# Routed experts in blocks of 256 slots, with one expert's weights held on chip

### What does this kernel compute?

```python
h_s = _experts_mlp(u, g_shared, W1_s, b1_s, W2_s, b2_s).sum(axis=-2)   # 2 shared experts
scores = jax.nn.sigmoid(u @ centroids)
gpk, i_topk = jax.lax.top_k(scores, K)                                 # K = 2 of E_R = 8
gk = gpk / scores.sum(axis=-1, keepdims=True)
routed_all = _experts_mlp(u, g_routed, W1_r, b1_r, W2_r, b2_r)         # 1024 -> 4096 -> gelu -> 1024
routed_topk = jnp.take_along_axis(routed_all, i_topk[..., None], axis=2)
h_r = (gk[..., None] * routed_topk).sum(axis=-2)
return u + h_s + h_r
```

### What does the change do?

A block has 256 slots, so `NB` becomes 23 by the same bound. The ring of the routed stage goes; each of the 16 chunks has a slot of its own (`wsl`), eight in `XR` and eight in `BIG`. Where a block has the expert of the block before, 104 of the 128 row indices are pushed past a bound, and the gather leaves those rows out; 24 rows are fetched in any case. A chunk's gather waits for the block before to have used that slot. Since `BIG` is wanted, the sums are stored to `base_d` and loaded back behind the last block. The first matmuls move 256 columns instead of 512; PSUM banks are fixed; one store per block takes both halves.

```diff
-BT = 512
+BT = 256
 NB = (2 * NTOK + NER * (BT - 1)) // BT
...
+        def wsl(j):
+
+            o = (6, 7, 4, 5, 0, 1, 2, 3)[j % 8] * 2048
+            return (XR[:, o:o + 2048] if j < 8 else
+                    BIG[:, (j - 8) * 2048:(j - 7) * 2048]).bitcast(BF16)
...
+            WB, SK = OH1[:, 0:NB], OH1[:, 32:32 + NB]
...
+            tsc(WB, EB, 1024.0, None, ALU.mult).then_inc(sem["dve"], up("dve"))
+            tto(SK[:, 1:NB], EB[:, 1:NB], EB[:, 0:NB - 1],
+                ALU.is_equal).then_inc(sem["dve"], up("dve"))
...
+            stt(WB[:, 1:NB], SK[:, 1:NB], TAB[:, T_SKIP:T_SKIP + 1], WB[:, 1:NB],
+                ALU.mult, ALU.add).then_inc(sem["dve"], up("dve"))
...
                     for dg in range(G):
                         last = tensor.matmul(
-                            ps[bank(b, 0, hd % 4)][:, :],
-                            ring[c % RING][:, dg * 512 + hd % 4 * 128:
-                                           dg * 512 + hd % 4 * 128 + 128],
+                            ps[hd % 4][:, 0:BT],
+                            wsl(j)[:, dg * 512 + hd % 4 * 128:
+                                   dg * 512 + hd % 4 * 128 + 128],
                             xT(b)[:, dg * BT:(dg + 1) * BT],
                             start=(dg == 0), stop=(dg == G - 1))
...
-                            for tgl in range(4):
+                            for tgl in range(2):
                                 last = tensor.matmul(
-                                    ps[bank(b, 1 - dmh, tgl)][:, :],
-                                    hb[:, hd * BT + tgl * 128:
-                                       hd * BT + (tgl + 1) * 128],
-                                    ring[c % RING][:, hc * 512:(hc + 1) * 512],
+                                    ps[4 + dmh * 2 + tgl][:, :],
+                                    hbr[:, hd * BT + tgl * 128:
+                                        hd * BT + (tgl + 1) * 128],
+                                    wsl(j)[:, hc * 512:(hc + 1) * 512],
                                     start=(hd == 0), stop=(hd == NH - 1))
...
+                for j in range(16):
+                    if b:
+                        gpsimd.wait_ge(sem["pe"], at("pe", "used", b - 1, j))
+                    elif j < 4:
+                        gpsimd.wait_ge(sem["pe"], at(
+                            "pe", "chunk", held[(4, 5, 2, 3)[j]]))
+                    elif j == 4:
+                        gpsimd.wait_ge(sem["pe"], at(
+                            "pe", "mm2s", NM - 1, 3, NTG - 1, 1))
+                    elif j % 2 == 0 and j >= 8:
+                        gpsimd.wait_ge(sem[f"ev{(j - 8) // 2}"],
+                                       at(f"ev{(j - 8) // 2}", 0))
                     gpsimd.indirect_dma_start(
...
+                        out=wsl(j), out_offset=None,
+                        in_=dr["WR1" if j < 8 else "WR2"][:, :],
                         in_offset=bass.IndirectOffsetOnAxis(
...
+                            ap=WIX[:, b * 8 + j % 8:b * 8 + j % 8 + 1], axis=0),
+                        bounds_check=limit, oob_is_err=False).then_inc(
+                            sem[f"w{j}"], up16(f"w{j}", b))
...
+                        sync.dma_start(out=base_d[tg * 128:(tg + 1) * 128, :],
+                                       in_=otile(tg)).then_inc(
+                            sem[f"ev{tg // 4}"], up16(f"ev{tg // 4}", 0))
             ystore(sync, NB - 1)
...
+            for tg in range(NTG):
+                sync.dma_start(out=otile(tg),
+                               in_=base_d[tg * 128:(tg + 1) * 128, :]).then_inc(
+                    sem[f"bl{tg // 4}"], up16(f"bl{tg // 4}", 0))
...
+    p = np.arange(128)
+    tab[:, T_SKIP] = np.where((p % 8 == 0) | ((p % 4 == 0) & (p % 64 < 32)),
+                              0.0, float(NER * 1024))
```

More of the change, by code:

```diff
@@ L39 @@
 CH0 = (0, 20, 36)
-NSC = 52
 T_IOTA, T_RST, T_KBT = 0, 8, 136
@@ L45 @@
 T_PIDX = T_CHP + 8
+T_SKIP = T_PIDX + 1
 T_M8 = T_PIDX + 8
@@ L139, in emit_program @@
     k_d = nc.dram_tensor("kd", [NG, 255, 8], F32, kind="Internal")
+    base_d = nc.dram_tensor("based", [TC, D], F32, kind="Internal")
     yd_d = nc.dram_tensor("ydd", [NB * BT, D], F32, kind="Internal")
@@ L175, in emit_program @@
                "yg0", "yg1", "yg2", "yg3", "out")
+        ct.add(*[f"w{j}" for j in range(16)], *[f"ev{i}" for i in range(4)],
+               *[f"bl{i}" for i in range(4)])
         ct.add(*[f"x{i}" for i in range(8)], *[f"t{i}" for i in range(TRING)])
@@ L322, in xs, with yst @@
             return SSb[:, j % 4 * 512:(j % 4 + 1) * 512].bitcast(BF16)
-        def xT(b):
[L325 to L335, removed]
+        def wsl(j):
+            o = (6, 7, 4, 5, 0, 1, 2, 3)[j % 8] * 2048
+            return (XR[:, o:o + 2048] if j < 8 else
+                    BIG[:, (j - 8) * 2048:(j - 7) * 2048]).bitcast(BF16)
+        hbr = MXS[:, 0:4096].bitcast(BF16)
+        def xT(b):
+            return MXS[:, 4096 + b % 2 * 1024:5120 + b % 2 * 1024].bitcast(BF16)
+        rows_sb = MXS[:, 6144:7168].bitcast(BF16)
+        def yst(b, dmh, tgl):
+            o = b % 2 * 2048 + tgl * 1024 + dmh * 512
+            return WBUF[:, o:o + 512]
         def b1t(b):
@@ L341, in b2t @@
             return SSb[:, b % 2 * 1024:(b % 2 + 1) * 1024]
-        def bank(b, s, i):
-            return (b + s) % 2 * 4 + i
         def ygt(tg, k):
@@ L353, in emit_program @@
         DCH = [(m, q, j) for m in range(NM) for q in range(4) for j in range(4)]
-        RCH = [(b, j) for b in range(NB) for j in range(16)]
         before, held = {}, {}
-        for n in ([CH0[m] + q * 4 + j for m, q, j in DCH]
-                  + list(range(NSC, NSC + len(RCH)))):
+        for n in [CH0[m] + q * 4 + j for m, q, j in DCH]:
             before[n] = held.get(n % RING)
@@ L718, in vec @@
             EB = RK[:, 0:NB]
-            CMP = OH1[:, 0:8 * NB].rearrange("p (b e) -> p b e", e=8)
+            CMP = COEF[:, 256:256 + 8 * NB].rearrange("p (b e) -> p b e", e=8)
             own()
@@ L734, in vec @@
                 [128, NB]), ALU.mult, ALU.add).then_inc(sem["dve"], up("dve"))
-            stt(WIX.rearrange("p (b c) -> p b c", c=8),
-                EB.unsqueeze(2).broadcast_to([128, NB, 8]), 1024.0,
+            WB, SK = OH1[:, 0:NB], OH1[:, 32:32 + NB]
+            own()
+            tsc(WB, EB, 1024.0, None, ALU.mult).then_inc(sem["dve"], up("dve"))
+            tto(SK[:, 1:NB], EB[:, 1:NB], EB[:, 0:NB - 1],
+                ALU.is_equal).then_inc(sem["dve"], up("dve"))
+            own()
+            stt(WB[:, 1:NB], SK[:, 1:NB], TAB[:, T_SKIP:T_SKIP + 1], WB[:, 1:NB],
+                ALU.mult, ALU.add).then_inc(sem["dve"], up("dve"))
+            own()
+            tto(WIX.rearrange("p (b c) -> p b c", c=8),
+                WB.unsqueeze(2).broadcast_to([128, NB, 8]),
                 TAB[:, T_CHP:T_CHP + 8].unsqueeze(1).broadcast_to([128, NB, 8]),
-                ALU.mult, ALU.add).then_inc(sem["dve"], up("dve", "wix"))
+                ALU.add).then_inc(sem["dve"], up("dve", "wix"))
             for m in range(1, NM):
@@ L748, in rows_in @@
                         [:, :, tgl * 128:(tgl + 1) * 128],
-                        psb[bank(b, 0, tgl)].rearrange("p (dg t) -> p dg t",
-                                                       t=128),
+                        psb[tgl].rearrange("p (dg t) -> p dg t", t=128),
                         cv8(2).unsqueeze(2).broadcast_to([128, G, 128]),
@@ L755, in vec @@
             for b in range(NB):
+                vector.wait_ge(sem[f"b12_{b % 2}"], at(f"b12_{b % 2}", b))
+                if b >= 2:
+                    vector.wait_ge(sem[f"yst{b % 2}"], at(f"yst{b % 2}", b - 2))
                 for dmh in range(2):
@@ L758, in vec @@
                         rows_in(b + 1)
[L759 to L764, removed]
                     vector.wait_ge(sem["pe"], at("pe", "mm2r", b, dmh))
-                    for tgl in range(4):
-                        tto(yst(dmh, tgl), ps[bank(b, 1 - dmh, tgl)][:, :],
+                    for tgl in range(2):
+                        tto(yst(b, dmh, tgl), ps[4 + dmh * 2 + tgl][:, :],
                             b2t(b)[:, dmh * 512:(dmh + 1) * 512],
@@ L773, in vec @@
             for tg in range(NTG):
+                if tg % 4 == 0:
+                    vector.wait_ge(sem[f"bl{tg // 4}"], at(f"bl{tg // 4}", 0))
                 vector.wait_ge(sem[f"yg{tg % 4}"], at(f"yg{tg % 4}", tg))
@@ L956, in act @@
                     scalar.wait_ge(sem["pe"], at("pe", "mm1r", b, hd))
-                    fn(hb[:, hd * BT:(hd + 1) * BT],
-                       ps[bank(b, 0, hd % 4)][:, :], AF.Gelu,
+                    fn(hbr[:, hd * BT:(hd + 1) * BT],
+                       ps[hd % 4][:, 0:BT], AF.Gelu,
                        bias=b1t(b)[:, hd:hd + 1]).then_inc(
@@ L1129, in rows_in @@
                 tensor.wait_ge(sem["rows"], at("rows", b))
[L1130 to L1133, removed]
+                for tgl in range(2):
```

(95 more changed lines are left out.)

### What did one profiled run look like?

How to read it: one execution, slowest core, us unless ns; L and a number is a source line. 1 busy time by engine, 2 the same in 40 slices (tenths; PEclk the granted TensorE clock), 3 DMA queues, 4 the chain that set the end, 5 groups by cost and what they waited for, 6 DMA issues and landing times.

```text
span 4187.7 us, 46527 instructions; the slowest of 8 cores (4182.1 to 4187.7 us)
## 1 busy us (share of the span) xinstructions
PE 3768.5 (90%) x17479; PEld 2134.2 (51%) x17764; DVE 904.4 (22%) x1694; ACT 823.7 (20%) x1392; POOL 454.3 (11%) x467
## 2 busy tenths in 40 slices
PE   0899999479997569999999999999999999999991
PEld 0899999434444544444444444444444444444440
DVE  6333333241224522222222200000000000000004
ACT  3211111232111221111111122222221111111220
POOL 0000000030001221000000011111111111111103
PEclk9999999999998579999999999999999999999995
DMA  8455667646210054222222299999999999999987
GB/s 238 106 131 127 129 128 125 145 125 164 32 17 21 23 128 101 41 41 41 41 41 42 41 168 176 181 184 185 182 183 183 182 186 182 183 183 183 183 149 251
DMA packets 119739, 539.40 MB, mean 129 GB/s; under 512 B 12402, under 2 KB 14050, under 8 KB 80740
## 3 DMA queue, kind: packets, MB, share of 16 engines
q0 software_dynamic: 56400, 352.59, 48.8%
q1 hardware_dynamic: 62836, 183.68, 15.9%
q10 hardware_dynamic: 288, 0.13, 0.0%
HBM read 769.02 MB, written 69.33 MB: 200 GB/s over the span
## 4 chain that ended last, share of the span: by engine, by line
PE 88%; DVE 4%; DMA 4%; issue 2%; ACT 1%; SPq 0%; POOL 0%; DVEq 0%; ACTq 0%; POOLq 0%
PE ps L1154 20%; PE ps L1185 20%; PE ps L1070 16%; PE ps L1035 15%; PE ps L997 11%; PE ps L977 3%; PE ps L1002 2%; DMA SSb<-x 1%; DMA XR<-ydd,IDX 1%; PE ps L1090 1%; DMA BIG<-xpr 1%; PE ps L1135 1%; DVE SSb L429 1%; ACT STAT L787 1%; DVE MXS L369 1%
## 5 line engine op out<-in xcount | busy, mean ns | idle before, releaser
L787 ACT ACTIVATE XR<-ps,STAT 128x512 bf16<-128x512 f32 x480 | 329.9, 687 | 1360.2 <-PE ps L1154 1360.2
L1154 PE MATMUL ps<-MXS,XR 128*128 128x512 bf16 x2514 | 555.4, 380 | 6.6 <-DVE MXS L369 4.2
L1185 PE MATMUL ps<-XR 128*128 128x512 bf16 x2506 | 554.6, 379 | 2.8
L997 PEld LDWEIGHTS ps<-XR,MXS 128*128 128x128 f32 x2048 | 502.2, 336 | 0.0
L1070 PE MATMUL ps<-XR 128*128 128x512 bf16 x2259 | 496.4, 379 | 2.4
L997 PE MATMUL ps<-XR,MXS 128*128 128x16 f32 x2048 | 489.5, 389 | 0.0
L369 DVE TENSOR_TENSOR BIG<-ps,BIG 128x512 f32<-128x512 f32 x384 | 265.4, 691 | 1017.7 <-PE ps L1070 1016.6
L787 ACT ACTIVATE XR<-ps,BIA 128x512 bf16<-128x512 f32 x384 | 263.6, 686 | 956.1 <-PE ps L1035 956.0
L1154 PEld LDWEIGHTS ps<-MXS,XR 128*128 128x128 bf16 x2560 | 250.8, 98 | 307.0 <-issue 6.2
L1185 PEld LDWEIGHTS ps<-XR 128*128 128x128 bf16 x2560 | 250.1, 98 | 299.9
L1035 PE MATMUL ps<-MXS,XR 128*128 128x512 bf16 x1756 | 387.8, 380 | 13.8 <-DVE IDX L372 12.0
(11 more groups left out here) (123 smaller groups left out, 1985.1 us busy)
## 6 DMA issues: line engine op xcount, KB each, us to landing
MXS<-kd SPq DMA_DIRECT2D x128, 512.0 KB, 4.8
XR<-WS POOLq DMA_DIRECT2D x32, 1024.0 KB, 9.3
WBUF<-WS POOLq DMA_DIRECT2D x16, 1024.0 KB, 13.1
SSb<-x SPq DMA_DIRECT2D x32, 512.0 KB, 3.7
xdd<-STAT SPq DMA_DIRECT2D x15, 1024.0 KB, 32.3
MXS<-xdd SPq DMA_DIRECT2D x15, 1024.0 KB, 57.6
ydd<-MXS SPq DMA_DIRECT2D x15, 1024.0 KB, 32.4
ydd<-STAT SPq DMA_DIRECT2D x15, 1024.0 KB, 31.3
```

Source lines behind the costliest of these rows:

```text
L787: return scalar.activation(out, in0, func, bias=bias, scale=scale, accum_out=acc)
L997: last = tensor.matmul(yv[:, d, :], tv[:, d, :], uv[:, d, :], start=(d == 0), stop=False)
L1154: last = tensor.matmul(ps[bank(b, 0, hd % 4)][:, :], ring[c % RING][:, dg * 512 + hd % 4 * 128: dg * 512 + hd % 4 * 128 + 128], xT(b)[:, d ...
L1185: last = tensor.matmul(ps[bank(b, 1 - dmh, tgl)][:, :], hb[:, hd * BT + tgl * 128: hd * BT + (tgl + 1) * 128], ring[c % RING][:, hc * 512: ...
```

### How long did it take before?

| | before |
|---|---|
| time, median of 3 runs | 4202.61 us |
| profiled execution, its time | 4189.34 us |
| its span, slowest core | 4187.7 us |
| TensorE busy | 3768.5 us (90%) |
| VectorE, ScalarE, GpSimd busy | 904.4, 823.7, 454.3 us |
| chain that ended last: TensorE | 88% |
| of it lines 1154 and 1185 (routed matmuls) | 20% and 20% |
| mean granted clock of TensorE | 0.967 of full speed |

### What did the forecast say?

The prediction took TensorE to bound the routed stage and summed 4203 - 395 (shorter blocks) + 85 (expert changes) + 50 (first block) + 29 (sums loaded back) = 3972, said as 3965 us, range 3850 to 4120.

### Faster or slower?

The edit saved 5.3% of the run time.

| | before | after |
|---|---|---|
| time | 4202.61 us | 3994.82 us |
| ratio, 95% interval | | 0.9472 [0.9423, 0.9521] |
| span of the profiled execution, slowest core | 4187.7 us | 3992.8 us |
| first transposes of the routed stage to the last matmul's end | 2403.6 to 4093.8 us | 2410.2 to 3878.7 us |
| behind it | 93.9 us | 114.1 us |

The ratio and every time in this document come from undisturbed executions, those in which neither die of the chip (cores 0 to 3, cores 4 to 7) fell behind the other at a lower clock. By the ratio the kernel became 5.3% faster (the two times of the table are 4.9% apart); 3965 us had been forecast.

A forecast was written before the change was run, and what follows sets the result against it.

The forecast's parts named there:

- TensorE's work, 15 blocks to 23 short ones: Routed stage: fifteen blocks of about 112.5 us (1690 us) become twenty-three of 56 us (1293 us), 395 us less.
- wait in the first block: Start of the routed stage: the first block finds two weight chunks loaded and waits about 50 us.
- seven changes of expert: Routed stage, blocks with a new expert: 10 to 15 us of stall for each of seven changes, 85 us together.
- sums loaded back, in the tail: Tail behind the last block: loading 8.4 MB back at the tail's 290 GB/s adds 29 us.
- a matmul of 256 columns keeps its pace: First matmuls of a routed block: 256 of 256 columns at about 108 ns each, weight load hidden, 27.6 us a block.
- A short matmul that stays at 125 ns: Routed stage, a likelier miss: the 256-column matmul takes 125 ns instead of about 108, adding 100 us.
- if a gather that leaves rows out were as dear as a full one: Counter-case, held unlikely: 23 blocks of 104 us on the transfer engines outlast TensorE's work; time near 4980 us.
- one load (16 full gathers and one block's other traffic: Transfer engines at a new expert: sixteen full gathers of about 5.8 us take 93 us, a block's other traffic 11 us.
- the 1.8 blocks in which it can run: Chunk fetches wait until the block before has used their slot, so a new expert's load spans 1.8 blocks.
- a lower clock: Routed stage, a likelier miss: TensorE's clock falls behind the stalls; no size given.
- storing the sums: Before the routed stage: storing the sums hides under the last dense quarter, at no cost in the sum.

### Why was the prediction off by 30 us, and which term was too small?

The forecast was 3965 us; 3994.82 us was measured. Its sum, term by term, against the two traces' slowest cores (spans 4187.7 and 3992.8 us):

| term | forecast | measured |
|---|---|---|
| TensorE's work, 15 blocks to 23 short ones | -395 us | 1690 to 23 x 56.46 = 1299: -391 us |
| wait in the first block | +50 us | 102.2 - 56.46 = +46 us |
| seven changes of expert | +85 us | +124.5 us |
| sums loaded back, in the tail | +29 us | 93.9 to 114.1: +20 us |
| stage begins later (the dense stage before it already does) | 0 | 2403.6 to 2410.2: +7 us |
| together | -231 us | -194 us |

The number came nearer than the sum, in part by luck. The sum gave 3972 us and was rounded down to 3965. Of its gain of 231 us the traces show 194; between the median times 208 us lie, because the profiled execution of the kernel before (4189.34 us) was 13 us shorter than its median. And the load of the sums, 9 us cheaper than forecast, hid part of the 39.5 us by which the changes of expert were dearer.

**The cause of the gain.** Smaller blocks hold fewer padding rows: 23 x 256 = 5888 slots instead of 15 x 512 = 7680, by the same bound. TensorE bounded the stage (busy 99.5% of a long stretch before), so its work shrank from 1690 to 1299 us. The forecast that a matmul of 256 columns keeps its pace, with the weight load hidden, held. In three blocks without a stall:

```profile
L1159 PE MATMUL ps<-MXS,XR 128*128 128x256 bf16 x767 | 84.4, 273 | 0.0
L1187 PE MATMUL ps<-BIG,MXS 128*128 128x512 bf16 x375 | 82.4, 379 | 0.5
```

That is 84.4/767 = 110 ns and 82.4/375 = 220 ns of busy time, about one half (9 of the 384 longer matmuls are missing from the trace). The Trainium skill's page "TensorE: Matmul & The Clock Gate", in its section "Back-to-back issue gap", gives 262 cycles for 256 columns as the gap of an isolated matmul, 109 ns at 2.4 GHz; the trace agrees, in a stream of matmuls that each have a new weight load. A short matmul that stays at 125 ns, 100 us in all, was one of the misses that the forecast held likelier than the others, without a row for the figure; it did not happen.

**What lets the gain through.** The smaller blocks pay only because an expert's weights stay. With every gather fetching all rows, and everything else as changed, the kernel took 4980.56 us: the transfer engines were full (busy share 1.01), TensorE waited 458.7 + 356.5 us for weight gathers, and a block lasted 105.3 us, although TensorE has 56.46 us of work in it at full clock. The forecast had named this as the way to the other side, if a gather that leaves rows out were as dear as a full one. It isn't: a block whose 16 gathers are short keeps the engines busy 0.51 of 56.46 us, 28.8 us. The trace of the changed kernel has the issues of weight gathers and the median us until they land, first in three blocks that only leave rows out:

```profile
BIG<-WR,IDX POOLq DMA_INDIRECT x24, 4.4
XR<-WR,IDX POOLq DMA_INDIRECT x24, 4.5
```

and around a change of expert (full and short ones together):

```profile
BIG<-WR,IDX POOLq DMA_INDIRECT x16, 56.7
XR<-WR,IDX POOLq DMA_INDIRECT x16, 55.8
```

4.4 us against 56.7: where rows are left out nothing queues, and around a change the gathers stand in line.

**The step that failed.** "I estimate 10 to 15 us of stall for each of seven changes", 85 us together; a change is a block whose expert is not that of the block before, so that all its weights are loaded. The seven measured 8.0 to 27.7 us, 124.5 us with their small after-effects. The estimate was about right for the three changes behind an expert of three blocks (8.0, 10.3, 11.6 us) and failed at the four behind an expert of two (17.4 to 27.7 us, 91 us together). The forecast set one load (16 full gathers and one block's other traffic, 93 + 11 us, which a block of full gathers bore out with 105.3 us) against the 1.8 blocks in which it can run, about 101 us; how 10 to 15 us follow from that it didn't say. It left out that the expert's other blocks need the transfer engines too: a block of short gathers holds them 28.8 us. An expert of two blocks thus needs 105.3 + 28.8 = 134 us of transfers in 2 x 56.46 = 113 us of TensorE's work, 21 us too many, close to the 23 us that such a change lost on average. An expert of three needs 163 in 169 us; nothing is left over there, and the 8 to 12 us are read as the load itself, which doesn't fit into its 1.8 blocks (no run tests it): the trace has TensorE's first wait for a gather only after 11 or 12 of the 16 new chunks, and the transfer engines were busy only 0.42 to 0.46 of the time just before the last of the three blocks, in which the load begins. The balance over a whole expert could have been drawn up beforehand, as 24/128 of 93 us and 11 us of other traffic make 28 us. Two runs bear the balance out. With 48 rows instead of 24 in each short gather, which adds about 17 us to a block that has no stall itself, the changes behind two blocks cost 14 to 22 us more and those behind three 22 to 24, and the kernel took 4143.04 us. With the other experts' loads left out, all blocks behind the first took 56.46 us and the kernel 3874.56: the seven changes cost 120 us.

**A part of the stall is clock.** The forecast named a lower clock as a risk and gave it no price. In the changed kernel's third block, the first change, TensorE was busy 63.64 us, about 7 more than in a block without waits, at a granted clock of 0.92. Over the stage the matmuls' busy time was 663.5/2875 = 231 ns for 512 columns and 659.3/5888 = 112 ns for 256, against 220 and 110 ns in blocks without a stall: 2944 x 11 + 5888 x 2 = some 44 us, first block included, on top of the 92.8 + 29.6 us of waits for gathers. Together that is 166 us, of 46 + 124.5 = 170 us that the first block and the changes lost. The matmuls of the changing block, from the timeline:

```profile
2597.61 6.35 PE L1159 MATMUL ps<-MXS,XR 128*128 128x256 bf16 x32 [4.36 <-DMA XR<-WR,IDX]
2604.37 3.40 PE L1187 MATMUL ps<-BIG,MXS 128*128 128x512 bf16 x15 [0.41 <-DMA BIG<-WR,IDX]
2610.30 5.12 PE L1187 MATMUL ps<-BIG,MXS 128*128 128x512 bf16 x16 [2.54 <-DMA BIG<-WR,IDX]
2616.36 3.61 PE L1187 MATMUL ps<-BIG,MXS 128*128 128x512 bf16 x16 [0.93 <-DMA BIG<-WR,IDX]
2622.55 5.30 PE L1187 MATMUL ps<-BIG,MXS 128*128 128x512 bf16 x15 [2.58 <-DMA BIG<-WR,IDX]
2628.78 3.61 PE L1187 MATMUL ps<-BIG,MXS 128*128 128x512 bf16 x16 [0.93 <-DMA BIG<-WR,IDX]
2635.23 3.61 PE L1187 MATMUL ps<-BIG,MXS 128*128 128x512 bf16 x16 [2.84 <-DMA BIG<-WR,IDX]
```

and the clock (the third figure from the end) in the first and the third of these pieces:

```profile
2597.00:2604.00 7.00, 6.35 (x32) 4.33 (x32) 0.00 (x0) 1.42 (x3) 0.00 (x0) 0.56 1.01 191
2610.30:2615.40 5.10, 5.10 (x16) 1.86 (x16) 0.00 (x0) 0.00 (x0) 0.00 (x0) 0.70 1.00 167
```

Sixteen matmuls of 512 columns took 5.12 us behind a wait of 2.54 us, and 3.61 us behind one of 0.93; the granted clock was 0.70 in the first, a mixture of 1.2 and 2.4 GHz. Not every such wait is paid twice: behind one of 2.84 us sixteen matmuls took 3.61 us again. The same page of the Trainium skill describes the case in "HAM oscillation — how this bites in real kernels": matmuls that wait for transfers begin again at the low clock, and pay beyond the wait. This trace agrees for three of the four longest waits in this block (4.36, 2.54 and 2.58 us), and not for the fourth.

**Two small terms.** The first block lost 46 us, 50 forecast, and storing the sums hid as forecast: GpSimd issued the eight gathers that overwrite them one every 1.3 us or so, without a wait for a store. Loading them back cost 20 us and not 29. The forecast charged the extra 8.4 MB at 290 GB/s, but the whole tail became faster: 26.2 MB took 93.9 us before (279 GB/s on average), and 34.6 MB take 114.1 us (304 GB/s).

### What carries over to other kernels?

When weights stay on chip over several blocks, draw up transfer time and matmul time for the whole run of blocks that shares them, the short transfers of the blocks in between included: the shortest runs are the dearest, and what does not fit comes out as a stall at the next change, not where it arises. Then set the load by itself against the stretch in which its buffers are free, since that can be too short even where the whole run has room. Add the slow matmuls behind the waits to the waits themselves. Shrinking a block to cut padding is safe on the matmul side as long as a block without a stall keeps its time per column; here it was the loading, and not TensorE, that made it a gain or an 18.5% loss.

### What did the runs show of the hardware that was not expected?

Leaving out rows by the bound is real, and one figure of the profile's page doesn't see it. "HBM read" was 1046.54 MB in the changed kernel, in the one that fetches all rows, and in the ones with 48 rows and with one load: the same to the last digit. What moved stands in the line of packets; here of the kernel with all rows, and then of the changed one:

```profile
DMA packets 134109, 680.33 MB, mean 137 GB/s; under 512 B 15362, under 2 KB 17138, under 8 KB 80628
```

```profile
DMA packets 134109, 475.95 MB, mean 119 GB/s; under 512 B 40322, under 2 KB 42098, under 8 KB 105588
```

The count of packets is the same, 134109; 24,960 of them became small, which is 104 rows x 240 short gathers. The runs with 48 rows and with one load fit the same count (34562 - 15362 = 80 x 240, and 51970 - 15362 = 104 x 352). A row left out still is a packet, but one of under 512 B; what such a packet costs by itself wasn't measured.
